# First-layer logits unrolled with transposes one couple ahead, and three more blocks of the dense recurrent unit in its first part

**Profiler page.** How to read it: one execution, slowest core, us unless ns; L and a number is a source line. 1 busy time by engine, 2 the same in 40 slices (tenths; PEclk the granted TensorE clock), 3 DMA queues, 4 the chain that set the end, 5 groups by cost and what they waited for, 6 DMA issues and landing times.

```text
span 4590.9 us, 41010 instructions
## 1 busy us (share of the span) xinstructions
PE 3448.0 (75%) x11680; PEld 1833.7 (40%) x11680; DVE 3262.1 (71%) x3949; ACT 1862.1 (41%) x2845; POOL 3281.4 (71%) x3166
## 2 busy tenths in 40 slices
PE   7999998745788654857888886878787787878640
PEld 4444444635334454733333333324333333433320
DVE  5897665058777318975778775996998799699740
ACT  3666665314666312445666664113222221322230
POOL 6777777775777778887777777756776775677376
PEclk9999999558999657979999998558777876877775
DMA  5333343211511320022111113004742771674000
GB/s 114 102 119 107 119 116 110 84 49 28 198 52 50 74 60 17 25 57 74 42 45 47 27 33 65 1 5 51 36 36 41 33 39 40 39 37 38 33 13 12
DMA packets 213703, 260.24 MB, mean 57 GB/s; under 512 B 89700, under 2 KB 145092, under 8 KB 212756
## 3 DMA queue, kind: packets, MB, share of 16 engines
q0 software_dynamic: 102592, 65.70, 17.9%
q1 hardware_dynamic: 110932, 192.43, 12.8%
HBM read 105.68 MB, written 132.94 MB: 52 GB/s over the span
## 4 chain that ended last, share of the span: by engine, by line
PE 26%; DVE 25%; issue 20%; POOL 18%; ACT 7%; DMA 2%; DVEq 1%; SPq 0%; ACTq 0%; POOLq 0%
POOL r L2675 9%; PE ps L623 8%; POOL h_tab L2657 5%; DVE r L1945 4%; POOL out L2657 4%; DVE r L1356 2%; DVE r L1849 2%; DVE r L1826 2%; ACT r L1779 2%; ACT r L1762 2%; PE ps L1919 1%; DVE r L1822 1%; DVE alpha L1937 1%; PE ps L1205 1%; DVE r L1255 1%
## 5 line engine op out<-in xcount | busy, mean ns | idle before, releaser
L2675 POOL DMA_INDIRECT r<-agg_tab,small x588 | 571.8, 972 | 322.6 <-issue 200.4
L2704 POOL DMA_INDIRECT r<-x_in,r x392 | 409.8, 1045 | 131.8 <-issue 119.1
L2649 POOL DMA_INDIRECT r<-x_tab,small x392 | 398.8, 1017 | 129.4 <-issue 128.0
L1700 PE MATMUL ps<-r,wt 128*128 128x512 f32 x496 | 284.4, 656 | 139.3 <-ACT r L1771 137.7
L1919 PE MATMUL ps<-l,stage 32*128 32x512 f32 x1176 | 324.0, 884 | 49.7 <-DVE alpha L1937 49.2
L2644 POOL DMA_INDIRECT pos_tab<-small x196 | 275.3, 1405 | 64.4 <-issue 61.8
L1822 DVE TENSOR_TENSOR r<-r 128x512 f32<-128x512 f32 x248 | 172.0, 694 | 189.3 <-ACT r L1762 188.4
L1779 ACT ACTIVATE r<-r,wt 128x512 f32<-128x512 f32 x248 | 179.0, 722 | 308.9 <-DVE r L1849 308.9
L2657 POOL DMA_INDIRECT h_tab<-r,small x196 | 209.6, 1069 | 117.2 <-issue 62.1
L1714 PE MATMUL ps<-r,wt 128*128 128x512 f32 x496 | 276.7, 642 | 21.3 <-DVE r L1832 21.3
L1937 DVE TENSOR_TENSOR alpha<-ps,r 128x1024 f32<-128x1024 f32 x196 | 238.1, 1215 | 75.9 <-PE ps L1919 55.0
(11 more groups left out here) (392 smaller groups left out, 8781.3 us busy)
## 6 DMA issues: line engine op xcount, KB each, us to landing
h_tab<-r SPq DMA_DIRECT2D x49, 512.0 KB, 3.9
r<-x_in SPq DMA_DIRECT2D x49, 256.0 KB, 3.0
x_tab<-stage SPq DMA_DIRECT2D x49, 256.0 KB, 4.0
x1d_tab<-stage SPq DMA_DIRECT2D x49, 256.0 KB, 4.3
r<-x1d_tab SPq DMA_DIRECT2D x49, 256.0 KB, 2.7
agg_tab<-stage SPq DMA_DIRECT2D x21, 448.0 KB, 2.4
r<-agg_tab,small POOLq DMA_INDIRECT x588
stage<-r SPq DMA_DIRECT2D x21, 448.0 KB, 4.8
```

The lines of the kernel that those rows point to most:

```text
L1700: mm(ps[:, 2 * s, :], gate(W_HH, 1), gx[par][s] if m < n else gh[s], start=True, stop=True)\
L2649: nc.gpsimd.indirect_dma_start(rows(t), None, table, bass.IndirectOffsetOnAxis(ap=index(t), axis=0)).then_inc(done, 16)
L2675: nc.gpsimd.indirect_dma_start(rows(t), None, table, bass.IndirectOffsetOnAxis(ap=index(t), axis=0)).then_inc((got_even, got_odd)[t // BT ...
L2704: nc.gpsimd.indirect_dma_start(rows_x[:, t, d * XF:(d + 1) * XF], None, x, bass.IndirectOffsetOnAxis(ap=ends[:, t:t + 1], axis=0)).then_in ...
```

**Starting point.**

| what | value |
|---|---|
| median time | 4580.64 us |
| the profiled execution's time, its span | 4592.7 us, 4590.9 us |
| busy: TensorE, VectorE, ScalarE, GpSimd | 75%, 71%, 41%, 71% of the span |
| first-layer logits | about 820 to 955 us |
| the same, products of two successive couples begin | 866.29 us, 871.51 us |
| first part of the GRU: its last transposed products | 1552.44 us |
| second-layer logits: first transposes | 1567.58 us |
| last gather of h rows issued on GpSimd, next pass begins | 1686.65 us, 1689.87 us |
| second part of the GRU: its first loads land | about 2143 us |
| next stage: bond load issued | 2834.72 us |

**Reference program.**

```python
h = x @ node_W.T + node_b + (drone_feat @ drone_W.T + drone_b)[batch]
for W, a_s, a_d, cb, g, lb in layers:                 # 2 layers, 4 heads of 64
    h = h + relu(layer_norm(gat_conv(h, src, dst, W, a_s, a_d, cb), g, lb))
x = layernorm(x + h @ out_W.T + out_b)
...
h = x                                                 # 4 steps
for _ in range(4):
    msg = einsum('eij,ej->ei', edge_mats, h[nbr])
    h = gru_cell(segment_sum(msg, dst), h)
out = layernorm(x + h)
```

**Patch.** The logits of the first layer lose their loops: all 28 couples are written out, and TensorE's order is the transposes of couple w + 1, then the products of couple w. ScalarE evicts the transposes of couple w + 1 ahead of the products of couple w, and its split of block b + 1 stands behind the transposes' eviction of the block's first couple. Banks and buffers stay the same. Apart from that, `GRU0` goes from 19 to 22: the GRU's first part has 22 dense blocks instead of 19 and its second 27 dense and 13 edge blocks instead of 30 and 13. Parts take three blocks a turn; the first part gets one more turn and the second one fewer.

```diff
-GRU0, DSTB = 19, -(-T * XF // 512)
+GRU0, DSTB = 22, -(-T * XF // 512)
...
             def pe_(pe):
-                def body(b, half, slot):
-                    pe.wait_ge(s_in, b + 1)
-                    for c, (q0, nq) in enumerate(COUPLES):
-                        w, g = NC * b + c, c % 2
-                        pe.wait_ge(s_xt, w + 1)
-                        for q in range(nq):
...
-                        t.then_inc(s_tr, 1)
-                        pe.wait_ge(s_xt, w + 3)
-                        pe.wait_ge(s_ht, w + 1)
...
-                loop(pe, EB, body)
+                def turn(w):
+                    b, slot, g, q0, nq = unit(w)
+                    if w % NC == 0:
+                        pe.wait_ge(s_in, b + 1)
+                    past(pe, s_xt, w - 1)
+                    for q in range(nq):
+                        for d in range(2):
+                            t = tr(ps[:, g, (2 * q + d) * P:(2 * q + d + 1) * P],
+                                   stg[slot][:, d * SB + (q0 + q) * P:d * SB + (q0 + q + 1) * P], ident)
+                    t.then_inc(s_tr, 1)
+
+                def product(w):
+                    b, slot, g, q0, nq = unit(w)
+                    pe.wait_ge(s_xt, w + 1)
+                    past(pe, s_ht, w - 1)
...
+                turn(0)
+                for w in range(UNITS):
+                    if w + 1 < UNITS:
+                        turn(w + 1)
+                    product(w)
...
             def act_(act):
...
+                split(0)
+                turned(0)
+                for w in range(UNITS):
+                    b, slot, g, q0, nq = unit(w)
+                    if w % NC == 0 and b + 1 < EB:
+                        split(b + 1)
+                    if w + 1 < UNITS:
+                        turned(w + 1)
+                    act.wait_ge(s_hm, w + 1)
+                    a(ht_flat[slot][:, q0 * 256:(q0 + nq) * 256].rearrange("p (q h c) -> p h q c", q=nq, h=2),
+                      ps[:, 2 + 2 * g:4 + 2 * g, 0:nq * P].rearrange("p h (q c) -> p h q c", q=nq),
+                      ACT.Identity, bias=dcol(D_C0)).then_inc(s_ht, 1)
```

More of the change, by code:

```diff
@@ L929, in gat_logits0, with past @@
             NC = len(COUPLES)
-            def sp_(sp):
-                def body(b, half, slot):
[L933 to L936, removed]
+            UNITS = NC * EB
+            def past(eng, done, n):
+                if n > 0:
+                    eng.wait_ge(done, n)
@@ L937, in body, with unit @@
+            def unit(w):
+                return w // NC, w // NC % 2, w % 2, *COUPLES[w % NC]
+            def sp_(sp):
+                for b in range(EB):
+                    sp.wait_ge(s_ht, NC * b + NC)
+                    sp.wait_ge(s_xt, NC * b + NC)
+                    sp.dma_start(h0d_dram[b], ht_flat[b % 2][:, 0:QB * 256]).then_inc(s_st, 16)
+                    sp.dma_start(xt_dram[b], xtb[b % 2]).then_inc(s_st, 16)
                     sp.wait_ge(s_st, 32 * b + 32)
                     sp.sem_inc(s_free, 1)
-                sp.sem_inc(s_free, 2)
@@ L941, in sp_ @@
-                loop(sp, EB, body)
             def pe_(pe):
                 mm, tr = nc.tensor.matmul, nc.tensor.transpose
-                def body(b, half, slot):
-                    pe.wait_ge(s_in, b + 1)
-                    for c, (q0, nq) in enumerate(COUPLES):
-                        w, g = NC * b + c, c % 2
-                        pe.wait_ge(s_xt, w + 1)
-                        for q in range(nq):
-                            for d in range(2):
-                                t = tr(ps[:, g, (2 * q + d) * P:(2 * q + d + 1) * P],
-                                       stg[slot][:, d * SB + (q0 + q) * P:d * SB + (q0 + q + 1) * P], ident)
-                        t.then_inc(s_tr, 1)
-                        pe.wait_ge(s_xt, w + 3)
-                        pe.wait_ge(s_ht, w + 1)
[L958 to L970, removed]
@@ new lines, in product @@
+                def product(w):
+                    b, slot, g, q0, nq = unit(w)
+                    pe.wait_ge(s_xt, w + 1)
+                    past(pe, s_ht, w - 1)
+                    rhs = xtb[slot].rearrange("p (q d c) -> p q d c", q=QB, d=2)[:, q0:q0 + nq, 1, :]
+                    for h in range(2):
+                        m = mm(ps[:, 2 + 2 * g + h, 0:nq * P], wt[:, (W_H0A, W_H0B)[h]:(W_H0A, W_H0B)[h] + P],
+                               rhs, start=True, stop=True)
+                    m.then_inc(s_hm, 1)
+                    if w % NC == 0:
+                        past(pe, s_l12, b)
+                    for q in range(q0, q0 + nq):
+                        for d in range(2):
+                            m = mm(ps[:, 6 + slot, 48 * q:48 * q + 48],
+                                   xtb[slot][:, q * 256 + d * P:q * 256 + (d + 1) * P],
+                                   dv[:, D_XL[d]:D_XL[d] + 48], start=d == 0, stop=d == 1)
+                    if w % NC == NC - 1:
+                        m.then_inc(s_lg, 1)
@@ L974, in act_, with split @@
+                turn(0)
[3 more added lines that the diff above has]
+                    product(w)
             def act_(act):
                 a = nc.scalar.activation
-                def split(b, slot):
+                def split(b):
                     act.wait_ge(x_in, b + 1)
-                    a(stg[slot].rearrange("p (d t f) -> p t d f", d=2, f=XF),
-                      rows_x[:, bass.ds(b * BT, BT), 0:2 * XF].rearrange("p t (d f) -> p t d f", d=2),
+                    a(stg[b % 2].rearrange("p (d t f) -> p t d f", d=2, f=XF),
+                      rows_x[:, b * BT:(b + 1) * BT, 0:2 * XF].rearrange("p t (d f) -> p t d f", d=2),
@@ L981, in split @@
                       ACT.Identity).then_inc(s_in, 1)
[L983 to L1002, removed]
+                def turned(w):
+                    b, slot, g, q0, nq = unit(w)
+                    if w % NC == 0:
+                        past(act, s_free, b - 1)
+                    act.wait_ge(s_tr, w + 1)
+                    a(xtb[slot][:, q0 * 256:(q0 + nq) * 256], ps[:, g, 0:nq * 256], ACT.Identity).then_inc(s_xt, 1)
@@ L1004, in dve_ @@
             def dve_(dve):
-                def body(b, half, slot):
+                dve.sem_inc(s_l12, 1)
+                for b in range(EB):
                     dve.wait_ge(s_lg, b + 1)
                     nc.vector.tensor_tensor(
-                        l12v[:, :, bass.ds(b * BT, BT)], ps[:, 6 + slot, 0:12 * BT].rearrange("p (t j) -> p j t", j=12),
+                        l12v[:, :, b * BT:(b + 1) * BT], ps[:, 6 + b % 2, 0:12 * BT].rearrange("p (t j) -> p j t", j=12),
                         dv[:, D_LC:D_LC + 12].unsqueeze(2).broadcast_to([P, 12, BT]), ALU.add).then_inc(s_l12, 1)
-                dve.sem_inc(s_l12, 2)
@@ L1012, in dve_ @@
-                loop(dve, EB, body)
                 dve.wait_ge(x_in, EB)
```

**Predicted.** First-layer logits were taken as bound by TensorE and its wait for ScalarE, the message stage by GpSimd's last gather of x. About 20 us from the logits and 16 us at the messages gave about 36 us off: 4544 us, from 4500 to 4558.

**After the run.** Faster: a run takes 0.82% less time than it did.

The changed kernel takes 4542.34 us (median of four runs, 4541.46 to 4545.59) against 4579.85 us for the kernel before in the same comparison (4578.0 to 4583.5): a ratio of 0.9918, with a 95% interval of 0.9901 to 0.9936, so 37.5 us less. The profiled execution has a span of 4543.8 us.

The account below looks back on a forecast made before the run.

Parts of the forecast that it names:

- the bound behind the moved blocks: At the message stage's start, GpSimd finishes x only 12 us ahead, so 16 of the GRU turn's 46.7 us come off.
- the wait for the bond load: First messages wait for a bond load until 2852.27; earlier loads leave that out, so messages start at 2836.
- the second layer was to catch up with the longer first part: After the GRU's first part, now ending at 1556, second-layer logits catch up and end about where they did.
- 20 us for the logits: First-layer logits: transposes put ahead close TensorE's 0.69 us waits, 2.8 us a block, about 20 us over seven blocks.
- That the clock might rise: First-layer logits: closer work lifts TensorE's granted clock from about 0.5 to full, up to 50 us more; 3 in 10.
- GpSimd's chain moves with it: GpSimd's chain follows the first-layer logits, so a full TensorE clock there takes up to 50 us more off.

**Why the prediction was right, and where its steps were not.**

**The main cause.** The message stage begins when the later of two things is there: GpSimd's last gather of x, with some 13 us of transposes and first products behind it, and the bond load, which is there 17.5 us after the end of the GRU's second part. The change moves both: GpSimd's gather by 23.5 us (2822.33 to 2798.85) and the GRU by 60.4 us (2834.72 to 2774.36). The messages therefore begin 40.2 us earlier (2852.27 to 2812.05), and the median falls by 37.5 us, from 4579.85 to 4542.34. GpSimd is now the later one, and what holds it is its gather of sorted edge rows, ahead of its scatter of h rows. With half of that gather left out the kernel took 4493.47 us, 48.9 us less than the changed kernel.

**Right: the time, the bound behind the moved blocks.** It was forecast that of the 46.7 us of one GRU turn only some 16 us come off, since GpSimd is done with x just 12 us ahead of the old start, and that the wait for the bond load goes. That is what the trace shows: 29.9 us lay between GpSimd's end and the messages before (2822.33 to 2852.27) and 13.2 us lie there now, so 16.7 us went. With the blocks alone moved, TensorE waited 33.94 us for GpSimd, which was done at 2824.58, and the time was 4571.68 us against 4578.74. That is less than 16 us, since one step did not hold there: the second layer was to catch up with the longer first part, but its first transposes came at 1608.78 instead of 1567.58, and GpSimd waited 6.95 us for its rows of x. With the logits changed as well they come at 1541.05, and that wait is not there.

**Mis-sized: 20 us for the logits.** The term counted the 0.69 us of ScalarE's eviction at each couple and left the clock as it was. The stage became 76 us shorter. Before, a couple took 5.22 us at a granted clock of 0.50 (1.2 GHz); after, 2.15 us at 0.97, nearly always 2.4 GHz. Closing the waits gives about 0.69 us of that, the clock the rest. It is the order of TensorE, with ScalarE's, that did it: unrolled but with transposes and products of one couple in the old order, the couple took 5.21 us at 0.50 again and the kernel 4567.78 us, hardly below what the moved blocks give. That the clock might rise had been allowed for, at 3 in 10.

**Failed: "GpSimd's chain moves with it".** By this, a rise of the clock would have brought up to 50 us more. The clock rose, and GpSimd's last gather of x was over 23.5 us earlier, where 20 had been counted without the clock: the chain has a pass ahead of the h scatter, the gather of edge rows, that was not in the sum. Before, GpSimd was done with its gather of edge rows at 1105.30 and stood 55.1 us for the first rows of h. After, the rows come some 77 us earlier (the scan ahead of them by 76.3), but the gather ends at 1148.13, 42.8 us later than before, so the scatter begins only 12.0 us earlier (55.1 less 42.8, with 0.3 us of issue). As all rows are then there, the scatter runs in 263.1 us instead of 273.1, and the next gather begins 22.1 us earlier. That this is close to the 20 us of the forecast is a coincidence: the logits' whole gain is 76 us, and the rest is waited away. With the gather halved, the scatter began at 1084.04 on the first rows, 77.0 us earlier than in the kernel before, and the 48.9 us that came off then are about what this step had promised.

**Why the gather of edge rows got longer.** Its 196 instructions had 132 us of the quiet logits before; now they have 55 us of them and run into VectorE's scan and the stage behind it. Busy time by stretch: the stretch, its length, busy us and instructions of PE, PEld, DVE, ACT and POOL (GpSimd), the granted clock, the DMA share, GB/s. First the logits of the kernel before, then the stages between logits and scan of the changed kernel:

```profile
823.00:955.00 132.00, 110.96 (x402) 92.41 (x402) 3.85 (x8) 40.11 (x61) 99.69 (x107) 0.50 0.32 94
```

```profile
878.00:1027.00 149.00, 78.57 (x596) 73.81 (x596) 126.68 (x145) 53.65 (x52) 118.43 (x92) 0.76 0.10 18
```

Beside the logits one instruction follows another by 1.25 us, in the stages with a busy VectorE by some 1.65 us on average. During the four scans only four are issued, 6.6 us apart. Timelines of the changed kernel, GpSimd and then VectorE:

```profile
1026.29 0.94 POOL L2661 DMA_INDIRECT nst<-edge_tab,small  x1 [0.30 <-issue]
1027.54 7.25 POOL L2661 DMA_INDIRECT nst<-edge_tab,small  x1 [0.30 <-issue]
1035.10 6.28 POOL L2661 DMA_INDIRECT nst<-edge_tab,small  x1 [0.30 <-issue]
1041.68 6.27 POOL L2661 DMA_INDIRECT nst<-edge_tab,small  x1 [0.30 <-issue]
1048.26 6.28 POOL L2661 DMA_INDIRECT nst<-edge_tab,small  x1 [0.30 <-issue]
1054.84 0.94 POOL L2661 DMA_INDIRECT nst<-edge_tab,small  x1 [0.30 <-issue]
```

```profile
1027.35 26.43 DVE L1368 TENSOR_TENSOR_SCAN r<-stage,r 128x3136 f32<-128x3136 f32 x4 [3.98 <-SPq L170]
```

A scan takes 6.6 us, and each gather instruction during one lasts 6.3 to 7.3 us where its neighbours last 0.94. Before, the scans ran from 1103.61 to 1130, while GpSimd had almost nothing to issue. The Trainium skill, page "SBUF — State Buffer", section "SBUF: two separate sides", says of the port pair that VectorE and GpSimd share that it is "an exclusive lock, not a bandwidth split", taken for a whole instruction, also by a VectorE operation with two inputs in SBUF against a GpSimd operation that reads SBUF. The trace agrees: the scan has two inputs in SBUF, and GpSimd's gather stands for one scan each time. Scan and gather were not taken apart in a run of their own, so that this lock is the cause is not shown. As an estimate from these counts: 107 instructions stood beside the logits before and 45 do now, so 58 more go at the slower pace (0.40 us each) and four during the scans (5.35 us each), about 45 us in all, where 42.8 were measured; the scans are about half of it.

**More than the sum of its parts.** The logits alone gave 4561.1 us, the blocks alone 4571.68, so 19 and 6 us off by their ratios to the kernel before on the same chip; together it is 37.5. With the logits alone GpSimd was done with x at 2795.72, but the GRU's second part ended at 2820.03 and its load was awaited until 2837.57. With the blocks alone it was the reverse, and GpSimd had the 6.95 us of waiting on top. Each half leaves the other bound standing, and the stage waits for the later one.

**Open.** With the blocks alone the messages began 15.1 us earlier in the traces, 10.5 if counted from the scatter of h rows, ahead of which nothing was changed; the median fell by 6 us (interval 1 to 10). The runs of the kernel before went from 4571.81 to 4586.92 us, so a comparison of two single traces is uncertain by some us. The same holds of the 40.2 us: the spans of the two traces differ by 47.1 us and not by 37.5, since the execution traced of the kernel before is 12 us above its median and that of the changed kernel 3 us. From the beginning of the messages to the end the former takes 1738.6 us, the traces of the five other kernels 1727.5 to 1731.8. Why it was longer there, no run shows.

**What to carry to other kernels.**

Where a stage waits for two queues, a gain is bounded by the one that is not touched: write down when each would be ready before adding up what is saved, and go back along the other queue to its last idle time, not only to the stage of the change, since 55 us of slack there bounded a gain of 76. A stage that gets shorter moves what is behind it onto other work of the neighbouring engine; here the scan fell on the gather and the slack shrank from 55 us to nothing. A producer turned one tile ahead can be worth far more than the wait that it closes if TensorE's granted clock was at its lower level (here 76 us of the stage, where the waits were counted at 20), so read the granted clock of the stretch before pricing it.

**What was not expected of the hardware.**

A wait of 0.69 us in 5.22 us went together with a clock at half for the whole of the first-layer logits: at 47.03 us busy of 55 the granted clock was 0.50, at 53.83 of 55 it was 0.97. But busy time alone does not tell the level. In the second-layer logits of the changed kernel, with its products of 24 columns, TensorE is busy throughout and stays at 1.2 GHz. Busy time by stretch: the stretch, its length, busy us and instructions of PE, PEld, DVE, ACT and POOL, the granted clock, the DMA share, GB/s:

```profile
1544.00:1610.00 66.00, 65.81 (x317) 64.21 (x317) 0.00 (x0) 14.10 (x36) 47.03 (x51) 0.50 0.33 83
```

The Trainium skill, page "TensorE: Matmul & The Clock Gate", section "What's actually happening", says that the gate is set by how busy TensorE has been of late. The first-layer logits agree with that; these 66 us, at 99.7% busy in the profile and 0.50, are not explained by it as far as the profile's busy time goes.
